# Another order of preparations, convolution blocks and normalisations between two expert loops

## What was changed

All four groups of the first half are prepared and padded before ScalarE and VectorE copy and add the first convolved block; in the second half the preparations of a group likewise come ahead of copies and adds of blocks. TensorE's order of turns, blocks, token turns and logits follows. `conv1` of the second half comes ahead of `ffn1` of the first in `NORMS`, and ScalarE's `normalise("ffn1", 0)` stands behind the root of `ffn1` of the second half.

```diff
 TURNS = (
...
-    + [("CT", 0, g, "D") for g in range(3)] + [("CO", 0, 0, "D"), ("CT", 0, 3, "D")]
-    + [("CO", 0, 1, "D"), ("CO", 0, 2, "D"), ("CT", 1, 0, "D"), ("CO", 0, 3, "D")] + [("RT1", 0, g, "A") for g in range(4)]
-    + [("CT", 1, 1, "D"), ("CT", 1, 2, "D"), ("CO", 1, 0, "D"), ("RT1", 1, 0, "A"), ("CT", 1, 3, "D")]
-    + [("CO", 1, 1, "D"), ("RT1", 1, 1, "A"), ("CO", 1, 2, "D"), ("RT1", 1, 2, "A"), ("CO", 1, 3, "D"), ("RT1", 1, 3, "A")]
+    + [("CT", 0, g, "D") for g in range(4)] + [("CO", 0, 0, "D"), ("CO", 0, 1, "D")]
+    + [("CT", 1, 0, "D"), ("CT", 1, 1, "D"), ("CO", 0, 2, "D"), ("CO", 0, 3, "D")]
+    + [("RT1", 0, 0, "A"), ("RT1", 0, 1, "A"), ("CT", 1, 2, "D"), ("RT1", 0, 2, "A"), ("RT1", 0, 3, "A")]
+    + [("CT", 1, 3, "D"), ("CO", 1, 0, "D"), ("RT1", 1, 0, "A"), ("CO", 1, 1, "D")]
+    + [("RT1", 1, 1, "A"), ("CO", 1, 2, "D"), ("CO", 1, 3, "D"), ("RT1", 1, 2, "A"), ("RT1", 1, 3, "A")]
...
 # TensorE
             convolve(0, 0)
             turn_half("CT", 0, "conv", 2)
-            turn_back(0, 0)
             convolve(0, 1)
             turn_half("CT", 0, "conv", 3)
+            turn_back(0, 0)
+            convolve(0, 2)
             turn_back(0, 1)
-            convolve(0, 2)
             convolve(0, 3)
+            turn_half("CT", 1, "conv", 0)
+            turn_half("CT", 1, "conv", 1)
             turn_back(0, 2)
-            turn_half("CT", 1, "conv", 0)
             turn_back(0, 3)
-            for g in range(4):
-                turn_tokens(1, 0, g)
-            for g in range(4):
-                logits(1, 0, g)
-            turn_half("CT", 1, "conv", 1)
             convolve(1, 0)
+            turn_tokens(1, 0, 0)
+            turn_tokens(1, 0, 1)
             turn_half("CT", 1, "conv", 2)
-            turn_back(1, 0)
-            turn_tokens(1, 1, 0)
+            turn_tokens(1, 0, 2)
+            turn_tokens(1, 0, 3)
+            logits(1, 0, 0)
+            logits(1, 0, 1)
             convolve(1, 1)
             turn_half("CT", 1, "conv", 3)
+            turn_back(1, 0)
+            logits(1, 0, 2)
+            logits(1, 0, 3)
+            convolve(1, 2)
+            turn_tokens(1, 1, 0)
             turn_back(1, 1)
-            convolve(1, 2)
+            convolve(1, 3)
...
 # ScalarE
             for g in range(4):
                 prepare(0, g)
                 pad(0, g)
-                if g:
-                    take_convolved(0, g - 1)
+            take_convolved(0, 0)
+            take_convolved(0, 1)
             prepare(1, 0)
+            take_convolved(0, 2)
+            pad(1, 0)
             take_convolved(0, 3)
-            pad(1, 0)
-            turned_tokens(1, 0)
-            root("ffn1", 0)
-            normalise("ffn1", 0)
             prepare(1, 1)
             pad(1, 1)
+            root("ffn1", 0)
+            prepare(1, 2)
+            turned_tokens(1, 0, (0, 1))
+            pad(1, 2)
+            turned_tokens(1, 0, (2, 3))
             take_convolved(1, 0)
-            prepare(1, 2)
-            pad(1, 2)
-            turned_tokens(1, 1, (0,))
-            take_convolved(1, 1)
             prepare(1, 3)
             pad(1, 3)
+            take_convolved(1, 1)
+            turned_tokens(1, 1, (0,))
             take_convolved(1, 2)
-            turned_tokens(1, 1, (1,))
             take_convolved(1, 3)
-            turned_tokens(1, 1, (2, 3))
+            turned_tokens(1, 1, (1, 2, 3))
             root("ffn1", 1)
+            normalise("ffn1", 0)
             normalise("ffn1", 1)
...
 # VectorE
             for g in range(4):
                 prepare(0, g)
                 pad(0, g)
-                if g >= 2:
-                    add_convolved(0, g - 2)
-                    convolved_statistics(0, g - 2)
+            add_convolved(0, 0)
+            convolved_statistics(0, 0)
             prepare(1, 0)
-            add_convolved(0, 2)
-            convolved_statistics(0, 2)
+            add_convolved(0, 1)
+            convolved_statistics(0, 1)
+            prepare(1, 1)
             pad(1, 0)
-            add_convolved(0, 3)
-            convolved_statistics(0, 3)
+            pad(1, 1)
+            for b in (2, 3):
+                add_convolved(0, b)
+                convolved_statistics(0, b)
             variances("ffn1", 0, 1e-5)
             scales("ffn1", 0)
-            prepare(1, 1)
-            pad(1, 1)
+            prepare(1, 2)
+            pad(1, 2)
+            prepare(1, 3)
+            pad(1, 3)
             choices(1, 0)
-            for g in (2, 3):
-                prepare(1, g)
-                pad(1, g)
-                add_convolved(1, g - 2)
-                convolved_statistics(1, g - 2)
-            for b in (2, 3):
+            for b in range(4):
                 add_convolved(1, b)
                 convolved_statistics(1, b)
```

More of the change, by code:

```diff
@@ L286, in program @@
             [("attn0", 0), ("attn1", 0), ("attn", 1)] + [("ffn0", s) for s in range(HALVES)]
-            + [(f"conv{g}", 0) for g in range(4)] + [("conv0", 1), ("ffn1", 0)]
-            + [(f"conv{g}", 1) for g in range(1, 4)] + [("ffn1", 1)])}
+            + [(f"conv{g}", 0) for g in range(4)] + [("conv0", 1), ("conv1", 1), ("ffn1", 0)]
+            + [("conv2", 1), ("conv3", 1), ("ffn1", 1)])}
         def space(n):
@@ L299, in last_in_space @@
             return max((i for i in NORMS.values() if i < n and space(i) == space(n)), default=None)
+        APPLIED = sorted(NORMS, key=lambda norm: (norm[0] == "ffn1", NORMS[norm]))
         def normal(stage, s):
@@ L307, in parts_before @@
         def parts_before(who, n):
-            return sum(len(norm_parts(who, stage)) for (stage, _), i in NORMS.items() if i < n)
+            norm, = (norm for norm, i in NORMS.items() if i == n)
+            return sum(len(norm_parts(who, stage)) for stage, _ in APPLIED[:APPLIED.index(norm)])
         def wait_normal(eng, stage, s, g):
@@ L813, in _ @@
             turn_half("CT", 0, "conv", 2)
-            turn_back(0, 0)
             convolve(0, 1)
             turn_half("CT", 0, "conv", 3)
+            turn_back(0, 0)
+            convolve(0, 2)
             turn_back(0, 1)
-            convolve(0, 2)
             convolve(0, 3)
+            turn_half("CT", 1, "conv", 0)
+            turn_half("CT", 1, "conv", 1)
             turn_back(0, 2)
-            turn_half("CT", 1, "conv", 0)
             turn_back(0, 3)
-            for g in range(4):
-                turn_tokens(1, 0, g)
-            for g in range(4):
-                logits(1, 0, g)
-            turn_half("CT", 1, "conv", 1)
             convolve(1, 0)
+            turn_tokens(1, 0, 0)
+            turn_tokens(1, 0, 1)
             turn_half("CT", 1, "conv", 2)
-            turn_back(1, 0)
-            turn_tokens(1, 1, 0)
+            turn_tokens(1, 0, 2)
+            turn_tokens(1, 0, 3)
+            logits(1, 0, 0)
+            logits(1, 0, 1)
             convolve(1, 1)
             turn_half("CT", 1, "conv", 3)
+            turn_back(1, 0)
[3 more added lines that the diff above has]
+            turn_tokens(1, 1, 0)
             turn_back(1, 1)
-            convolve(1, 2)
+            convolve(1, 3)
+            logits(1, 1, 0)
             turn_tokens(1, 1, 1)
-            logits(1, 1, 0)
-            convolve(1, 3)
             turn_back(1, 2)
             logits(1, 1, 1)
+            turn_back(1, 3)
             turn_tokens(1, 1, 2)
-            turn_back(1, 3)
             logits(1, 1, 2)
@@ L1092, in variances @@
                 n = NORMS[stage, s]
-                if last_in_space(n) is not None:
-                    v.wait_ge(xn_ready["A"], parts_before("A", last_in_space(n) + 1))
+                last = last_in_space(n)
+                if last is not None:
+                    stage_before, = (norm[0] for norm, i in NORMS.items() if i == last)
+                    v.wait_ge(xn_ready["A"], parts_before("A", last) + len(norm_parts("A", stage_before)))
                 tiles = norm_tiles(stage)
```

## What the kernel has to compute

```python
x = x + _L0_conv_ref(_ln_c(x), w_qkv, w_out, b_out)       # attention
t = _to_tokens(x)
t = t + _L0_ffn_ref(_ln_t(t), Wg, W1, W2)                 # top 2 of 8 experts
x = _from_tokens(t, x)
x = x + _L1_conv_ref(_ln_c(x), kernel, bias)              # 3x3, 8 groups
t = _to_tokens(x)
t = t + _L1_ffn_ref(_ln_t(t), Ws, bs, W1, b1, W2, b2)     # top 1 of 8 experts
return _from_tokens(t, x)
```

## The kernel as it stood

| what | value |
|---|---|
| median of 3 runs | 569.91 us (569.28 to 572.71) |
| the profiled execution: its time | 569.22 us |
| the profiled execution: its span | 566.3 us |
| PE busy in the span | 441.9 us (78%) |
| ACT busy | 289.4 us (51%) |
| DVE busy | 277.5 us (49%) |
| POOL busy | 250.6 us (44%) |
| convolution matmuls in the chain of waits (line 710) | 12% of the span |

### One profiled run, no edit

One profiled execution on the slowest core, in us unless ns is written; L12 is line 12 of the kernel. 1 busy time (PEld: TensorE's weight loads), 2 busy tenths in 40 slices (PEclk: granted clock), 3 DMA queues, 4 the chain that ended last, 5 costly groups with the idle time before them and its releaser, 6 DMA issues.

```text
span 566.3 us, 11081 instructions
## 1 busy us (share of the span) xinstructions
PE 441.9 (78%) x2935; PEld 379.1 (67%) x2935; DVE 277.5 (49%) x1054; ACT 289.4 (51%) x714; POOL 250.6 (44%) x263
## 2 busy tenths in 40 slices
PE   3999997375999999999702889577995398989891
PEld 2565877275999999999601557455775287877781
DVE  6965638982444444444323542544148244444440
ACT  3684667733666666666401111711136187667660
POOL 2109000454445444444277777500003367777752
PEclk9999999555999999999955779777786599999997
DMA  6900000111222222222211111690034522222220
GB/s 183 293 2 0 1 1 2 75 75 35 64 66 69 65 65 65 65 65 66 42 55 49 51 52 51 133 281 1 0 74 91 104 63 76 69 73 65 77 52 0
DMA packets 46396, 38.46 MB, mean 68 GB/s; under 512 B 7085, under 2 KB 41146, under 8 KB 46112
## 3 DMA queue, kind: packets, MB, share of 16 engines
q1 hardware_dynamic: 38928, 21.94, 14.2%
q0 software_dynamic: 7440, 16.19, 11.2%
HBM read 24.99 MB, written 13.57 MB: 68 GB/s over the span
## 4 chain that ended last, share of the span: by engine, by line
PE 53%; DMA 14%; DVE 14%; issue 8%; POOL 6%; ACT 3%; POOLq 1%; DVEq 0%; SPq 0%; ACTq 0%
PE bank L740 13%; PE bank L710 12%; PE bank L731 11%; DMA xg<-rows,src 10%; PE bank L590 4%; PE bank L724 3%; PE bank L634 3%; POOL ws L512 3%; DMA rows<-xd 2%; POOL result L544 2%; DVE stats L1086 2%; PE bank L602 1%; PE bank L647 1%; PE bank L668 1%; ACT xd L874 1%
## 5 line engine op out<-in xcount | busy, mean ns | idle before, releaser
L537 POOL DMA_INDIRECT xg<-rows,src x110 | 109.0, 991 | 96.2 <-PE bank L724 41.7
L740 PE MATMUL bank<-ws,hidden 128*128 128x128 f32 x880 | 121.9, 282 | 0.0
L731 PE MATMUL bank<-xgT,hidden 128*128 128x128 f32 x880 | 119.4, 280 | 0.2 <-ACT hidden L980 0.2
L731 PEld LDWEIGHTS bank<-xgT,hidden 128*128 128x128 f32 x880 | 110.0, 196 | 0.7 <-issue 0.7
L740 PEld LDWEIGHTS bank<-ws,hidden 128*128 128x128 f32 x880 | 107.4, 192 | 3.5
L512 POOL DMA_INDIRECT ws<-by_slot,pos_i x64 | 62.4, 975 | 29.5 <-issue 19.2
L528 POOL TENSOR_TENSOR xpad_lo<-xpad_lo,signed_id 128x576 fp32r<-128x576 f32 (+1 forms) x12 | 20.3, 1691 | 121.9 <-DVE xpad_lo L1212 121.9
L980 ACT ACTIVATE hidden<-w 128x512 f32 x110 | 70.2, 638 | 4.3 <-issue 2.6
L970 ACT ACTIVATE hidden<-bank 128x512 f32<-128x512 f32 x71 | 42.4, 597 | 45.3 <-PE bank L731 45.3
L1378 DVE TENSOR_SCALAR y<-bank,wt 128x128 f32<-128x128 f32 x71 | 24.9, 351 | 81.9 <-PE bank L740 81.9
L965 ACT ACTIVATE hidden<-bank,b_cols 128x128 f32<-128x128 f32 x156 | 44.6, 369 | 29.2 <-PE bank L731 29.1
(11 more groups left out here) (167 smaller groups left out, 666.4 us busy)
## 6 DMA issues: line engine op xcount, KB each, us to landing
w<-in_L_ffn_W SPq DMA_DIRECT2D x16, 512.0 KB, 6.0
by_slot<-y SPq DMA_DIRECT2D x71, 64.0 KB
rows<-xd SPq DMA_DIRECT2D x4, 1040.0 KB, 6.9
X<-in_x SPq DMA_DIRECT2D x8, 256.0 KB, 5.6
rows<-X SPq DMA_DIRECT2D x2, 1024.0 KB, 8.5
xg<-rows,src POOLq DMA_INDIRECT x110
ws<-by_slot,pos_i POOLq DMA_INDIRECT x64, 2.5
result<-y,to POOLq DMA_INDIRECT x39, 2.3
```

The lines of the kernel that those rows point to most:

```text
L537: pool.indirect_dma_start(out=xg[t.u][:, 0:ROWS[l]], out_offset=None, in_=rows[l], in_offset=bass.IndirectOffsetOnAxis(ap=src[t.u][:, 0:1] ...
L731: ins = pe.matmul(to_, w1_tile[t.r][:, k * P:(k + 1) * P], xgT[t.r][:, :], start=True, stop=True)
L740: ins = pe.matmul(p_y[t.r][:, 0:P], hT[t.r][:, k * P:(k + 1) * P], w2_tile[t.r][:, k, :], start=(k == 0 and not l), stop=(k == FC - 1))
```

## Expected

TensorE's eight convolution blocks, each behind turn, pad and normalisation on in-order engines, were taken to set the pace. 14.5 us gained up to the last block minus 4.5 in the tail gave 10 us: 560 us, range 554.5 to 566.

## On the chip

The kernel now needs 3.0% less time.

The kernel takes 554.31 us after the change (551.75 to 555.43, 4 runs) against 570.84 us before (569.28 to 572.71, 4 runs): a ratio of 0.9703, 95% interval [0.9654, 0.9751]. It is 16.5 us faster. The time lies just under the predicted range, and the gain is 1.65 times the 10 us that were forecast. The profiled execution took 551.75 us, with a span of 549.9 us.

The account below looks back on a forecast made before the run.

Parts of the forecast that it names:

- The pause between the fourth block and the fifth: Between the expert loops, TensorE's fifth block would start some 6 us after the fourth instead of 17, giving 11 us.
- The first four blocks: First half's convolution blocks on TensorE: the fourth block was expected about 2.5 us earlier.
- the copy of a block that holds back the next group's square root: On ScalarE, the last group's square root stands behind a convolution's copy; its reciprocal waits 6.40 us until 394.40.
- The last four blocks: Second half's convolution blocks on TensorE: turns and pads still needed between them, 1 us taken from there.
- a block's price at either clock: One convolution block on TensorE takes at most 9.36 us at the mixed clock and 7.06 at the full one.
- The price in the tail: Behind the last block, sixteen normalisations add 6.3 us before the exponential; less 1.7 us slack, stored rows come 4.5 us later.
- The second loop is only shifted: The second expert loop, after the changed stretch, should only be shifted, with work in all staying the same.
- The way to a loss: TensorE's new in-order queue waits where the old one waited; only the tail's 4.5 us remain: 574.4 us.

## Afterwards

### Why the prediction had the direction right and the size wrong

The change reorders the queues of TensorE, ScalarE and VectorE between the two expert loops. The kernel became 16.5 us faster (570.84 to 554.31 us, ratio 0.9703 [0.9654, 0.9751]); 10 us had been forecast. The main cause is the order of the queues: with the new order, and ScalarE's sixteen normalisations of the first half not moved to the end, the ratio was 0.9692; with these moved and the old order, it was 1.0018 [0.998, 1.0057]. The order gains in two ways. It shortens the pauses between the eight convolution blocks, four for each half of the tokens, by 17.6 us in all, and, as the pauses are shorter, TensorE keeps its full clock, which shortens the blocks by 8.2 us (66.9 to 58.7 us). A longer tail takes 5.9 us of that back.

- **The pause between the fourth block and the fifth: the size right, the reason only in part.** Forecast 11 us, measured 10.1 (17.04 to 6.97). The prediction put this pause down to the normalisations (6.26 us) in front of the next group's square root. They held that root up by 3.0 us only: its variances were done at 362.5, and it ran at 365.47. Moving the normalisations alone left 14.1 us, because the variances themselves were late: VectorE took the last adds, statistics and scales of the first half before it added the next group's fetched rows. The new order prepares that group first, and its root runs 1.6 us behind the fourth block (348.36 against 346.76) in place of 12.9. That the forecast came so near is in part luck.
- **The first four blocks: the step that failed.** The prediction gave them 2.5 us, without a working; they gained 8.2 (42.8 to 34.6 us), 4.5 in pauses and 3.7 in the blocks. The prediction named the copy of a block that holds back the next group's square root for the last group only; it did so here too, and with the roots ahead of the copies the pauses of 4.7 us behind the first and the second block fell to 1.9 and 2.7. With the new order for these four blocks alone they gained the same 8.2 us (42.8 to 34.5) and the kernel went from 571.18 to 565.05 us.
- **The last four blocks: the other step that failed.** The prediction named a block's price at either clock, "at most 9.36 us for a block at the mixed clock" and 7.06 at the full one, but put the change of clock at nothing and took 1 us in all for what the order would bring here. They gained 7.5 us (45.8 to 38.3), 4.5 of them in the blocks. The clock was a result of the order. In the old order six of the eight blocks began at a granted clock of 0.50, in the new one two. With extra matmuls in five of the old order's pauses, the blocks fell to the same 58.7 us and the kernel from 569.8 to 560.72 us, with the order as it was.
- **The price in the tail: right in kind, 4.5 us forecast, 5.9 measured.** The 6.3 us of normalisations stand in front of the exponential, as said. The prediction left out that one token turn more, a turn of tokens for the router, now stands behind the last block. With the normalisations in ScalarE's idle time behind the copy of the sixth block, the tail came down by 4.8 us and the kernel took 546.99 us; the other 1.1 us stayed, with three token turns there in place of two.
- **The second loop is only shifted: right.** From the landing of the stored rows to the span's end it took 121.0 us before and 122.1 after.
- **The way to a loss did not happen.** The prediction's strongest case against a gain was that TensorE's new queue waits where the old one did. It still waits there, but 7.0 us lie between the fourth block and the fifth in place of 17.0, and the last block ended at 392.0 us in place of 415.45.

The three terms that the prediction put at 2.5 + 11 + 1 = 14.5 us measured 8.2 + 10.1 + 7.5 = 25.8, and with the tail 25.8 - 5.9 = 19.9 us. The spans differ by 16.4, because in the profile after the change the first block began 2.4 us later and the second loop took 1.1 us longer. Both lie outside the change, and without them the forecast would have been further off.

How much the shorter pauses and the kept clock would each bring without the other in the new order was not tried, nor was the new order of the last four blocks without that of the first four; the 8.2 us of the blocks are shown for the old order with filled pauses and read from the trace for the new.

### What to carry to other kernels

Where several in-order engines serve one chain, look for a step that is ready but stands behind one that waits for the block before: here a square root that was ready stood 2.8 us behind the copy of the first block and 6.2 us behind that of the sixth. How long the work in front takes is not yet what it costs: normalisations of 6.26 us held a root up by 3.0 us, as its own input was late. When such an order changes, do not carry a matmul's duration over from the old trace; see first whether the pauses had brought the clock down, and price the block at the clock that the new pauses allow. Work that is moved out of the way needs a place where its engine is idle: at the end of the queue it cost 5.9 us, together with one more token turn there; put into a stretch in which ScalarE had waited 8.4 us, it gave 4.8 us of them back.

### What was not expected of the hardware

That more work on TensorE makes the kernel faster had no place in the prediction. It was expected, at 8 to 10 us, once the clock had been read from the traces, and it came: with 52 matmuls more the kernel went from 569.8 to 560.72 us.

The same queue does not always keep the clock. With the same order up to there and nearly the same wait just ahead of the sixth block (1.08 and 1.07 us before the last turn), its first nine matmuls took 2.56 us in the profile after the change and 3.72 in that with the first half's normalisations in ScalarE's idle time. TensorE's timeline after the change:

```profile
367.31 2.56 PE L714 MATMUL bank<-xpad_hi,conv_hi 128*128 128x512 f32 x9
```

and with the normalisations in idle time:

```profile
365.65 3.72 PE L714 MATMUL bank<-xpad_hi,conv_hi 128*128 128x512 f32 x9
```

What decided it there, the runs do not show; it makes a microsecond of difference at one block.
